# The feed-forward stage of a decoder layer: rows turned in mid-step, the load queue walked by steps, the slot table built two steps later

## The chip, the cores and the metric

The kernel runs on one core of one Trainium2 chip. The metric is the time of one execution in device microseconds. The engines are TensorE (PE; its weight loads are listed apart as PEld), VectorE (DVE), ScalarE (ACT), GpSimd (POOL) and SyncE (SP), which here only issues DMAs. Each engine works through its own list of instructions in order; they meet only at semaphores.

## The reference

The layer is `x + attention(norm(x))`, then `x + cross_attention(norm(x), ctx)`, then `x + ffn(norm(x))`, on x of 4 x 512 tokens x 512 channels in float32. The change touches only the last part:

```python
logits = xf @ gate_w.T                      # 2048 tokens, 8 experts
probs = softmax(logits)
topk_p, topk_i = top_k(probs, 2)
comb = (one_hot(topk_i, 8) * topk_p[..., None]).sum(1)
h = silu(xf @ w1[e].T) * (xf @ w2[e].T)     # 352 wide, every expert e
y = einsum(h @ w3[e].T, comb)               # weighted by comb
sh = silu(xf @ sw1.T) * (xf @ sw2.T) @ sw3.T   # shared expert, 704 wide
return y + sh
```

The kernel does not compute every expert for every token: it sorts the tokens by the two experts that each picked, and runs each expert on its own tokens alone.

## The kernel before, in words

**Tiles and steps.** The 16 tiles of 128 tokens all pass the shared expert, which is cut in two halves of 352 columns. The routed tokens fill up to 39 tiles of 128 rows. `ffn_steps` (L271) lays all this out as 71 steps: 22 steps for the first 11 tiles of the shared expert (two steps a tile), 39 routed steps, 10 steps for the last 5 tiles of the shared expert. A step is one tile of rows against one block of weights (w1, w2 and w3 of 352 columns). The routed tiles lie in 24 slots, 15 of two tiles and 9 of one; a slot uses one block of weights, which the slot table `slot_i` names. The steps are numbered from 0, so the routed ones are 22 to 60.

**What a step does.** TensorE computes in float32 by three products of split numbers (high times high, low times high, high times low). `hidden(i)` (L1175) is 12 matmuls for w1 into bank H1, then 12 for w2 into H2. Then come `turn_hidden(i-1)` (three transposes of the gated hidden rows of the step before), `turn_x` (L1140: four transposes of the rows of the next step's tile, whenever the next step starts a new tile) and `results(i-2)` (nine matmuls with w3). In steps 0 to 3 three tiles of router logits are turned and multiplied in between (`turn_for_logits`, `logits`).

**What surrounds it.** ScalarE (loop at L1418) makes the high halves: `high_w` of the next block's w1 and w2 in the step before that block's first, `high_x` of the turned rows, `high_hidden`, `high_w` of w3, besides `silu` and the copy of routed results (`take_result`). VectorE (loop at L1753) makes the low halves in the same manner: `low_w(0)`, `gated` (silu times the w2 product), `low_w(1)`, `low_hidden`, `low_x` (L1615), `low_w(2)`, then sums. `hidden(i+1)` of a new tile waits for `low_x` of that tile. A turn writes one of two banks in the order of the list `TURNS` (L332) and waits until the bank's last turn has been split or copied.

**Routing.** In step 4 VectorE picks the experts, in step 6 (`RANK_STEP`) it computes each token's place (`places`) and behind it the table of slots (`slots`). GpSimd then scatters the token rows to `rows_x` in DRAM by 32 indirect DMAs.

**The load queue.** SP reads the slot table (`value_load`), and issues the loads of weights into a ring of three buffers (`load_piece`, L627: w1 when the last step with the old block has its w1 product, s_h1; w2 likewise, s_h2; w3 when that step's result is in, s_y, which PE reaches two steps later), the loads of sorted rows into four buffers (`take_rows`, L656, when the rows before in that buffer are turned, s_ft) and the stores of routed results (`keep_rows`, L662, s_ya). The order of this list is by slots (L692 to L705): for slot s the w1 and w2 of load s+4, the rows, the w3 of load s+4, the stores of slot s-1. At the end GpSimd gathers the stored rows back when all are stored, and VectorE adds them (`mix`).

Of the kernel before, what the change touches and what calls it, by code (L numbers as in the profile page):

```python
# [246 lines left out]
N_ROUTED = (TOP * BATCH * SEQ - EXPERTS) // P + EXPERTS  # L247
# [58 lines left out]
def tiles_of(s):  # L306

    return [routed(FFN[i].x) for i in range(LOAD_FIRST[2 + s], LOAD_LAST[2 + s] + 1)]
# [12 lines left out]
def logits_in(i):  # L321

    first = min(TILES, EARLY_LOGITS + STEP_LOGITS * i)
    return range(first, min(TILES, first + STEP_LOGITS))


def turns_of(i):

    return [x for x in range(N_Y) if X_FIRST[x] == i + 1]
# [1 line left out]

TURNS = [("g", 0), ("x", 0)] + [("g", t) for t in range(1, EARLY_LOGITS)]  # L332
for step_n in range(N_FFN):
    TURNS += [("g", t) for t in logits_in(step_n)] + [("x", x) for x in turns_of(step_n)]
LAST_LOGITS = max(i for i in range(N_FFN) if len(logits_in(i)))
PICK_STEP = LAST_LOGITS + 1
RANK_STEP = PICK_STEP + 2
# [30 lines left out]
def build(nc, x, ctx_in, w_qkv_t, w_proj_t, gate_t, w1_t, w2_t, w3_t, kinds, out):  # L368
# [11 lines left out]
    with ExitStack() as whole:  # L380
# [229 lines left out]
        def _(sp):  # L610
# [16 lines left out]
            def load_piece(which, load):  # L627


                buf = load % RING  # L630
                if 2 <= load < 2 + N_SLOT:
                    col = COLUMN[load - 2]
                    block = sp.value_load(slot_i[0:1, col:col + 1], min_val=0, max_val=EXPERTS - 1)
                else:
                    block = EXPERTS + (load if load < 2 else load - 2 - N_SLOT)
                if load >= RING:
                    last = LOAD_LAST[load - RING]
                    if which < 2:
                        sp.wait_ge((s_h1, s_h2)[which], last + 1)
                    else:  # L640
                        sp.wait_ge(s_y, last + 1)
                if which < 2:
                    sp.dma_start(w12_raw[buf][:, :, which, :], (w1_v, w2_v)[which][:, :, bass.ds(block * WIDE, WIDE)])\
                        .then_inc(s_wd[which][buf], 16)
                else:
                    sp.dma_start(w3_raw[buf][:, :, :], w3_t[bass.ds(block * WIDE, WC * P), :]
                                 .rearrange("(i p) n -> p i n", p=P)).then_inc(s_wd[which][buf], 16)
# [8 lines left out]
            def take_rows(q):  # L656

                if q >= 4:
                    sp.wait_ge(s_ft, HEAD_TILES + q - 4 + 1)
                sp.dma_start(mixed[:, q % 4, :], rows_x[row_of(q):row_of(q) + P, :]).then_inc(s_xr[q % 4], 16)  # L660

            def keep_rows(q):  # L662

                sp.wait_ge(s_ya, q + 1)
                sp.dma_start(rows_y[row_of(q):row_of(q) + P, :], y_s[:, q % Y_RING, :]).then_inc(s_ys[q % Y_RING], 16)
# [20 lines left out]
                load_piece(which, 2)  # L686
            for q in range(2, 4):
                take_rows(q)
            for which in range(3):
                load_piece(which, 3)  # L690
            taken, kept = 4, 0
            for s in range(N_SLOT):  # L692

                for which in range(2):
                    load_piece(which, s + 4)
                while taken < N_ROUTED and taken - 4 <= tiles_of(s)[-1]:
                    take_rows(taken)
                    taken += 1

                load_piece(2, s + 4)  # L700
                if s >= 1:
                    for q in tiles_of(s - 1):
                        keep_rows(q)
            for q in tiles_of(N_SLOT - 1):
                keep_rows(q)  # L705
            for b in range(2):
                sp.wait_ge(s_mix, TOP * TOK_TILES * (b + 1))
                sp.dma_start(out_v[b], res[:, b * TOK_TILES:(b + 1) * TOK_TILES, :]).then_inc(s_out, 16)
# [186 lines left out]
        def _(pe):  # L895
# [244 lines left out]
            def turn_x(n):  # L1140

                bank = bank_of_turn("x", n)
                if routed(n) is not None:
                    q = routed(n)
                    pe.wait_ge(s_xr[q % 4], 16 * (q // 4) + 16)
                    src = mixed[:, q % 4, :]
                elif n < HEAD_TILES:
                    src = fn_all[:, n, :]
                else:
                    pe.wait_ge(s_fn, TILES + TAIL_TILES)  # L1150
                    src = fn[:, tile_of(n) - HEAD_TILES, :]
                turn_row(bank, src).then_inc(s_ft, 1)
# [22 lines left out]
            def hidden(i):  # L1175

                step = FFN[i]
                buf, xb = step.load % RING, step.x % 2
                first = LOAD_FIRST[step.load] == i
                if X_FIRST[step.x] == i:  # L1180
                    pe.wait_ge(s_fl, step.x + 1)
                for k in range(2):
                    if first:
                        pe.wait_ge((s_b1, s_b2)[k], step.load + 1)
                    if i:

                        pe.wait_ge((s_si, s_hd)[k], i)
                    products(pe, ps[:, (H1, H2)[k], 0:WIDE],
                             [(f[:, xb, c, :], w[buf][:, c, k, :])
                              for w, f in ((w12h, x_h), (w12l, x_h), (w12h, x_l)) for c in range(KC)])\  # L1190
                        .then_inc((s_h1, s_h2)[k], 1)

            def turn_hidden(i):

# [35 lines left out]
            for i in range(N_FFN):  # L1230
                hidden(i)
                for t in logits_in(i):
                    turn_for_logits(t)
                    if t > logits_in(i)[0]:
                        logits(t - 1)
                if i:
                    turn_hidden(i - 1)
                if len(logits_in(i)):
                    logits(logits_in(i)[-1])
                for n in turns_of(i):  # L1240
                    turn_x(n)
                if i >= 2:
                    results(i - 2)
                if i == RANK_STEP:
                    ranks()
# [6 lines left out]
        def _(act):  # L1252
# [132 lines left out]
            def silu(i):  # L1385

                act.wait_ge(s_h1, i + 1)
                if i >= 2:

                    act.wait_ge(s_ht, i - 1)  # L1390
                act.activation(hid[:, i % 2, :], ps[:, H1, 0:WIDE], ACT.Silu).then_inc(s_si, 1)
# [26 lines left out]
            for i in range(N_FFN):  # L1418
                ahead = FFN[i + 1].load if i + 1 < N_FFN and LOAD_FIRST[FFN[i + 1].load] == i + 1 else None
                if ahead is not None:  # L1420
                    high_w(0, ahead)
                silu(i)
                for t in logits_in(i):
                    take_for_logits(t)
                if ahead is not None:
                    high_w(1, ahead)
                if i:
                    high_hidden(i - 1)
                for n in turns_of(i):
                    high_x(n)  # L1430
                if i and LOAD_FIRST[FFN[i].load] == i:
                    high_w(2, FFN[i].load)
                if i >= 2 and routed(FFN[i - 2].y) is not None:
                    take_result(FFN[i - 2].y)
                if i == PICK_STEP:
                    act.wait_ge(s_lb, 1)
                    act.activation(gprob[:, :, :], logit[:, :, :], ACT.Exp).then_inc(s_la, 1)
# [4 lines left out]
        def _(dve):  # L1442
# [310 lines left out]
            for i in range(N_FFN):  # L1753
                ahead = FFN[i + 1].load if i + 1 < N_FFN and LOAD_FIRST[FFN[i + 1].load] == i + 1 else None
                if ahead is not None:
                    low_w(0, ahead)
                gated(i)
                if ahead is not None:
                    low_w(1, ahead)
                if i == 0:  # L1760
                    roots(dve, count, norm, TILES - TOK_TILES, TOK_TILES, s_pow, 3 * BATCH)
                for t in logits_in(i + 1):
                    normal_row(fn_all[:, t, :], t)
                if i:
                    low_hidden(i - 1)
                for n in turns_of(i):
                    low_x(n)
                if i and LOAD_FIRST[FFN[i].load] == i:
                    low_w(2, FFN[i].load)
                if i >= 2 and FFN[i - 2].closes and routed(FFN[i - 2].y) is None:  # L1770
                    add_result(FFN[i - 2].y)
                if i == PICK_STEP:
                    softmax_and_picks()
                if i == RANK_STEP:
                    places()
                    slots()
                if TAIL_AT - 1 - TAIL_TILES <= i < TAIL_AT - 1:
                    normal_row(fn[:, i - (TAIL_AT - 1 - TAIL_TILES), :], HEAD_TILES + i - (TAIL_AT - 1 - TAIL_TILES))
                for n in range(mixed_before(i), mixed_before(i + 1)):
                    mix(n)  # L1780
# [45 lines left out]
```

## Time and profile before

| | |
|---|---|
| median of 3 runs | 1998.1 us (1997.7 to 2000.79) |
| the profiled execution's own time | 2000.77 us |
| its span, first to last instruction | 1999.0 us |
| mean granted TensorE clock | 0.973 |
| busy: PE / DVE / ACT / POOL | 1869.6 / 1086.7 / 968.9 / 261.8 us (94 / 54 / 48 / 13% of the span) |
| DMA | 131.64 MB, mean 66 GB/s |

The busy times are sums over stages that differ: attention to about 940 us, cross attention to about 1460 us, the feed-forward stage from there to the end. In the slices of the page the DMA engines are busy to six tenths or more only in the last eight slices (bar one short peak), where the routed weights and rows are moved. Idle time of an engine costs something only where the end of the kernel hangs on it, so the stage has to be read by its own waits.

### The profile page before, as it was taken

To read this page: it belongs to the slowest core of one execution; us is meant where nothing else is said; L and a number is where in the kernel's file an instruction comes from. 1 tells how busy PE (TensorE), PEld (TensorE's weight loads), DVE (VectorE), ACT (ScalarE), POOL (GpSimd) and SP (SyncE) were. 2 spreads that over 40 slices of the span, in tenths; PEclk is the share of its full clock that TensorE was granted. 3 is DMA by queue.
4 is the path that set the end of the run, shared out by engine and by line. 5 is a ranking of instruction groups with operands and counts; after the bars stand their busy time and mean duration, and the time that the engine had idled before them with its cause. 6 is when DMAs were issued, how large, how long until landed. Compare 5 with 4: busy or idle time off the path is not lost. (4 is left out here: it accounts for less than half of the span.)

```text
span 1999.0 us, 28767 instructions
## 1 busy us (share of the span) xinstructions
PE 1869.6 (94%) x9769; PEld 1315.3 (66%) x9769; DVE 1086.7 (54%) x2253; ACT 968.9 (48%) x1789; POOL 261.8 (13%) x751
## 2 busy tenths in 40 slices
PE   6999989999999989998899998998989999999998
PEld 4677667776677667765444443443378998888887
DVE  7433433342433433455777776778754236566656
ACT  3443434443433434333677766676642126566651
POOL 1000000000000000041242242433000500000014
PEclk9999989999899999999999998999989999999999
DMA  3000010000000000000000060000010427767666
GB/s 137 32 1 1 22 33 1 1 1 23 33 1 1 22 0 1 1 11 0 1 6 1 1 230 26 0 0 1 1 46 14 167 85 278 259 251 267 247 210 221
DMA packets 73393, 131.64 MB, mean 66 GB/s; under 512 B 4512, under 2 KB 35232, under 8 KB 73248
## 3 DMA queue, kind: packets, MB, share of 16 engines
q1 hardware_dynamic: 68128, 113.01, 16.0%
q0 software_dynamic: 5120, 16.78, 2.5%
q8 instruction: 80, 1.31, 0.3%
q14 instruction: 65, 0.53, 0.1%
HBM read 96.75 MB, written 33.03 MB: 65 GB/s over the span
## 5 line engine op out<-in xcount | busy, mean ns | idle before, releaser
L1519 DVE TENSOR_REDUCE xmax<-ps 128x1 f32<-128x512 f32 x512 | 328.9, 685 | 112.0 <-PE ps L1085 104.7
L1348 ACT ACTIVATE xp<-ps 128x1024 f32<-128x1024 f32 x256 | 262.9, 1029 | 139.8 <-PE ps L1096 135.9
L1281 ACT ACTIVATE probs<-ps,nmax 128x128 f32<-128x128 f32 (+3 forms) x256 | 135.5, 529 | 313.9 <-DVE nmax L1495 313.1
L1495 DVE TENSOR_REDUCE nmax<-ps 128x1 f32<-128x128 f32 (+3 forms) x256 | 126.0, 492 | 237.7 <-PE ps L927 232.0
L1085 PE MATMUL ps<-k,q 64*128 64x512 f32 x496 | 218.1, 480 | 33.8 <-DVE xmax L1519 33.8
L1085 PEld LDWEIGHTS ps<-k,q 64*128 64x128 f32 x496 | 86.2, 187 | 201.2 <-DVE xmax L1519 163.3
L927 PE MATMUL ps<-k_t,q_t 128*128 128x128 f32 (+3 forms) x512 | 200.7, 475 | 0.0
L1096 PE MATMUL ps<-q3m,k 64*128 64x512 f32 x512 | 182.3, 453 | 0.0
L149 PE MATMUL ps<-ident,probs 128*128 128x128 f32 x704 | 129.1, 289 | 44.2 <-DVE probs L1503 28.2
L1006 PE MATMUL ps<-pt,v_s 128*128 128x128 f32 (+3 forms) x512 | 159.5, 457 | 2.7 <-ACT pt L1319 2.5
L149 PEld LDWEIGHTS ps<-ident,probs 128*128 128x128 f32 x704 | 90.7, 147 | 103.3 <-issue 67.2
L1107 PE MATMUL ps<-xp,vx 128*32 128x512 f32 x1024 | 140.3, 622 | 1.4 <-issue 1.3
L143 PE MATMUL ps<-w12h,x_h 128*128 128x352 f32 x568 | 120.0, 334 | 16.8 <-DVE x_l L1617 16.8
L143 PE MATMUL ps<-xh,wh 128*128 128x512 f32 x384 | 128.9, 457 | 2.1 <-DVE wl L1475 2.1
L736 POOL TENSOR_TENSOR rstd<-ve,half 128x4 f32<-128x4 f32 x9 | 11.2, 1248 | 876.1 <-DVE ve L162 876.1
L1006 PEld LDWEIGHTS ps<-pt,v_s 128*128 128x128 f32 x512 | 87.5, 200 | 57.9 <-ACT pt L1319 32.4
L1548 DVE TENSOR_TENSOR al<-ps,ah 128x512 fp32r<-128x512 f32 x64 | 44.3, 691 | 140.5 <-ACT ah L1324 140.5
L143 PEld LDWEIGHTS ps<-w12h,x_h 128*128 128x128 f32 x568 | 97.1, 193 | 32.3 <-DVE x_l L1617 28.7
L143 PE MATMUL ps<-w12h,x_l 128*128 128x352 f32 x568 | 116.3, 327 | 0.0
L143 PE MATMUL ps<-w12l,x_h 128*128 128x352 f32 x568 | 116.1, 327 | 0.0
L1635 DVE TENSOR_TENSOR hid<-ps,hid 128x352 f32<-128x352 f32 x71 | 37.2, 524 | 143.5 <-PE ps L143 143.4
L1553 DVE TENSOR_TENSOR res<-ps,res 128x512 f32<-128x512 f32 x64 | 44.2, 691 | 123.2 <-PE ps L143 123.2
(179 smaller groups left out, 3425.2 us busy)
## 6 DMA issues: line engine op xcount, KB each, us to landing
w_raw<-in_w_t SPq DMA_DIRECT2D x56, 704.0 KB, 7.5
w_raw<-in_w_t SPq DMA_DIRECT2D x28, 768.0 KB, 5.7
rows_x<-w_raw SPq DMA_DIRECT2D x1, 9984.0 KB, 30.2
mixed<-rows_x SPq DMA_DIRECT2D x39, 256.0 KB, 7.8
rows_y<-y_s SPq DMA_DIRECT2D x39, 256.0 KB, 5.8
w_raw<-in_w_qkv_t SPq DMA_DIRECT2D x4, 1536.0 KB, 6.7
res<-in_x SPq DMA_DIRECT2D x4, 1024.0 KB, 12.2
w_raw<-in_w_proj_t SPq DMA_DIRECT2D x4, 1024.0 KB, 5.1
```

Source lines behind the costliest of these rows:

```text
L143: last = pe.matmul(dst, lhs, rhs, start=(n == 0), stop=(n == len(pairs) - 1))
L149: return pe.matmul(dst, src, ident, start=True, stop=True, is_transpose=True)
L927: pe.matmul(ps[:, S_BANK + u % 2, 0:w], q_t[:, b % 2, h, i * P:w], k_t[:, b % 2, 0:w], start=False, stop=True, skip_group_check=True).then ...
L1006: ins = pe.matmul(ps[:, O_BANK + h % 2, j * P:], v_s[:, b % 2, j, :], pt[:, j, j * P:], start=(j == TOK_TILES - 1), stop=True, skip_group_ ...
L1085: pe.matmul(ps[:, XS + op[1] % 2, :], q3[half_of(h), (kv + 1) % 2, h // 2, i * P:(i + 1) * P], k3[half_of(h), (kv + 1) % 4, :], start=True ...
L1096: ins = pe.matmul(ps[:, XST + 2 * (t % 2) + h % 2, :], k3[half_of(h), kv % 4, t * P:(t + 1) * P], q3m[half_of(h), pair, :], start=True, st ...
L1107: ins = pe.matmul(ps[VW * h:VW * (h + 1), XO, :], vx[:, before % 4, j, :], xp[:, (kv - 1) % 2, h, j, :], start=(j == 0), stop=(j == TOK_TI ...
L1281: act.activation(probs[:, u % 4, 0:w], ps[:, S_BANK + u % 2, 0:w], ACT.Exp, bias=nmax[:, u % 4:u % 4 + 1], accum_out=rsum[:, u % 4:u % 4 + ...
L1348: act.activation(xp[:, kv % 2, 2 * pair:2 * pair + 2, t, :], ps[:, XST + 2 * (t % 2):XST + 2 * (t % 2) + 2, :], ACT.Exp, scale=X_SCALE).th ...
L1495: dve.tensor_reduce(nmax[:, u % 4:u % 4 + 1], ps[:, S_BANK + u % 2, 0:w], AX_X, ALU.max, negate=True).then_inc(s_max, 1)
L1519: dve.tensor_reduce(xmax[:, slot, i, h:h + 1], ps[:, bank + u % 2, :], AX_X, ALU.max, negate=True).then_inc(s_xmax, 1)
L1548: dve.tensor_tensor(al[:, op[1] % QPG, :], ps[:, O_BANK + op[1] % 2, :], ah[:, op[1] % QPG, :].bitcast(F32), ALU.subtract).then_inc(s_al, 1)
```

## The change

The transposes of the next tile's rows move from behind `turn_hidden` to the middle of `hidden`, between the w1 and the w2 product; `high_x` and `low_x` move up accordingly on ScalarE and VectorE, and the list `TURNS` is ordered to match. The load queue's loop runs over steps: in pass i come the rows whose buffer is freed by step i's turn, the w1 and w2 of the load whose old block has step i as its last, the w3 of the load whose old block had step i-2 as its last, and the stores of step i-2. `slots` is built in step 8. The arithmetic is the same.

```diff
--- before.py
+++ after.py
@@ -331,7 +331,7 @@
 
 TURNS = [("g", 0), ("x", 0)] + [("g", t) for t in range(1, EARLY_LOGITS)]
 for step_n in range(N_FFN):
-    TURNS += [("g", t) for t in logits_in(step_n)] + [("x", x) for x in turns_of(step_n)]
+    TURNS += [("x", x) for x in turns_of(step_n)] + [("g", t) for t in logits_in(step_n)]
 LAST_LOGITS = max(i for i in range(N_FFN) if len(logits_in(i)))
 PICK_STEP = LAST_LOGITS + 1
 RANK_STEP = PICK_STEP + 2
@@ -686,23 +686,22 @@
                 load_piece(which, 2)
             for q in range(2, 4):
                 take_rows(q)
-            for which in range(3):
-                load_piece(which, 3)
-            taken, kept = 4, 0
-            for s in range(N_SLOT):
-
-                for which in range(2):
-                    load_piece(which, s + 4)
-                while taken < N_ROUTED and taken - 4 <= tiles_of(s)[-1]:
-                    take_rows(taken)
-                    taken += 1
-
-                load_piece(2, s + 4)
-                if s >= 1:
-                    for q in tiles_of(s - 1):
+            for i in range(N_FFN + 2):
+
+
+                for q in range(4, N_ROUTED):
+                    if X_FIRST[HEAD_TILES + q - 4] == i + 1:
+                        take_rows(q)
+                for load in range(RING, N_LOAD):
+                    if LOAD_LAST[load - RING] == i:
+                        load_piece(0, load)
+                        load_piece(1, load)
+                for load in range(RING, N_LOAD):
+                    if LOAD_LAST[load - RING] == i - 2:
+                        load_piece(2, load)
+                for q in range(N_ROUTED):
+                    if X_LAST[HEAD_TILES + q] == i - 2:
                         keep_rows(q)
-            for q in tiles_of(N_SLOT - 1):
-                keep_rows(q)
             for b in range(2):
                 sp.wait_ge(s_mix, TOP * TOK_TILES * (b + 1))
                 sp.dma_start(out_v[b], res[:, b * TOK_TILES:(b + 1) * TOK_TILES, :]).then_inc(s_out, 16)
@@ -1189,6 +1188,10 @@
                              [(f[:, xb, c, :], w[buf][:, c, k, :])
                               for w, f in ((w12h, x_h), (w12l, x_h), (w12h, x_l)) for c in range(KC)])\
                         .then_inc((s_h1, s_h2)[k], 1)
+                    if k == 0:
+
+                        for n in turns_of(i):
+                            turn_x(n)
 
             def turn_hidden(i):
 
@@ -1237,8 +1240,6 @@
                     turn_hidden(i - 1)
                 if len(logits_in(i)):
                     logits(logits_in(i)[-1])
-                for n in turns_of(i):
-                    turn_x(n)
                 if i >= 2:
                     results(i - 2)
                 if i == RANK_STEP:
@@ -1420,14 +1421,14 @@
                 if ahead is not None:
                     high_w(0, ahead)
                 silu(i)
+                for n in turns_of(i):
+                    high_x(n)
                 for t in logits_in(i):
                     take_for_logits(t)
                 if ahead is not None:
                     high_w(1, ahead)
                 if i:
                     high_hidden(i - 1)
-                for n in turns_of(i):
-                    high_x(n)
                 if i and LOAD_FIRST[FFN[i].load] == i:
                     high_w(2, FFN[i].load)
                 if i >= 2 and routed(FFN[i - 2].y) is not None:
@@ -1754,6 +1755,8 @@
                 ahead = FFN[i + 1].load if i + 1 < N_FFN and LOAD_FIRST[FFN[i + 1].load] == i + 1 else None
                 if ahead is not None:
                     low_w(0, ahead)
+                for n in turns_of(i):
+                    low_x(n)
                 gated(i)
                 if ahead is not None:
                     low_w(1, ahead)
@@ -1763,8 +1766,6 @@
                     normal_row(fn_all[:, t, :], t)
                 if i:
                     low_hidden(i - 1)
-                for n in turns_of(i):
-                    low_x(n)
                 if i and LOAD_FIRST[FFN[i].load] == i:
                     low_w(2, FFN[i].load)
                 if i >= 2 and FFN[i - 2].closes and routed(FFN[i - 2].y) is None:
@@ -1773,6 +1774,7 @@
                     softmax_and_picks()
                 if i == RANK_STEP:
                     places()
+                if i == RANK_STEP + 2:
                     slots()
                 if TAIL_AT - 1 - TAIL_TILES <= i < TAIL_AT - 1:
                     normal_row(fn[:, i - (TAIL_AT - 1 - TAIL_TILES), :], HEAD_TILES + i - (TAIL_AT - 1 - TAIL_TILES))
```

## Rows read from the trace of the kernel before

**Rows 1.** Windows: length, busy us by engine, PE clock, DMA share, GB/s.

```profile
1556.20:1626.00 69.80, 69.80 (x414) 65.57 (x413) 18.29 (x32) 13.29 (x28) 22.13 (x23) 1.00 0.26 99
...
1643.40:1931.40 288.00, 275.59 (x1598) 250.65 (x1598) 189.05 (x200) 178.32 (x232) 0.00 (x0) 0.99 0.72 255
...
1931.40:1983.30 51.90, 51.90 (x306) 48.59 (x306) 33.79 (x53) 11.74 (x23) 30.79 (x31) 1.00 0.66 210
```

**Rows 2.** Timeline of ScalarE: one step's silu each (start us, us).

```profile
1540.84 0.47 ACT L1391 ACTIVATE hid<-ps 128x352 f32<-128x352 f32 x1 [4.25 <-PE ps L143]
...
1564.99 0.47 ACT L1391 ACTIVATE hid<-ps 128x352 f32<-128x352 f32 x1 [3.44 <-PE ps L143]
...
1571.25 0.47 ACT L1391 ACTIVATE hid<-ps 128x352 f32<-128x352 f32 x1 [3.54 <-PE ps L143]
...
1577.96 0.47 ACT L1391 ACTIVATE hid<-ps 128x352 f32<-128x352 f32 x1 [3.44 <-PE ps L143]
...
1636.09 0.47 ACT L1391 ACTIVATE hid<-ps 128x352 f32<-128x352 f32 x1 [2.27 <-PE ps L143]
...
1643.42 0.46 ACT L1391 ACTIVATE hid<-ps 128x352 f32<-128x352 f32 x1 [4.07 <-PE ps L143]
...
1931.42 0.47 ACT L1391 ACTIVATE hid<-ps 128x352 f32<-128x352 f32 x1 [1.14 <-PE ps L143]
```

**Rows 3.** Timeline of PEld: steps' starts that waited (idle us, releaser).

```profile
1493.56 0.63 PEld L143 LDWEIGHTS ps<-w12h,x_h 128*128 128x128 f32 x4 [1.64 <-DVE x_l L1617]
...
1548.20 0.66 PEld L143 LDWEIGHTS ps<-w12h,x_h 128*128 128x128 f32 x4 [3.05 <-DVE x_l L1617]
...
1641.18 0.63 PEld L143 LDWEIGHTS ps<-w12h,x_h 128*128 128x128 f32 x4 [0.79 <-DVE x_l L1617]
...
1662.96 0.62 PEld L143 LDWEIGHTS ps<-w12h,x_h 128*128 128x128 f32 x4 [1.22 <-DVE x_l L1617]
...
1922.95 0.62 PEld L143 LDWEIGHTS ps<-w12h,x_h 128*128 128x128 f32 x4 [0.79 <-DVE x_l L1617]
```

**Rows 4.** Waits of PEld in the stage: total us, times, longest us.

```profile
PEld ps L143 <- DVE x_l L1617: 28.7, 28, 3.1
```

**Rows 5.** Timeline of VectorE in one routed step.

```profile
1695.15 0.53 DVE L1635 TENSOR_TENSOR hid<-ps,hid 128x352 f32<-128x352 f32 x1 [0.96 <-PE ps L143]
...
1695.59 1.61 DVE L1629 TENSOR_TENSOR w12l<-w_raw,w12h 128x1408 fp32r<-128x1408 f32 x1
...
1697.12 0.55 DVE L1639 TENSOR_TENSOR hl<-ps,hh 128x384 fp32r<-128x384 f32 x1
...
1697.59 0.68 DVE L1617 TENSOR_TENSOR x_l<-ps,x_h 128x512 fp32r<-128x512 f32 x1
```

**Rows 6.** Timeline: SP's issues of a late load, ScalarE's wait for it.

```profile
1705.49 0.37 SPq L646 DMA_DIRECT2D w_raw<-in_w_t  x1
...
1708.34 1.75 SPq L643 DMA_DIRECT2D w_raw<-in_w_t  x2
...
1715.90 1.37 ACT L1380 CAST w12h<-w_raw 128x1408 fp32r<-128x1408 f32 x1 [3.26 <-DMA w_raw<-in_w_t]
```

**Rows 7.** Waits of SP on results: total us, times, longest us.

```profile
SPq L646 <- PE ps L1220: 147.9, 21, 14.8
```

**Rows 8.** Timeline of VectorE: slot table's first operation, and the one behind it.

```profile
1544.23 0.35 DVE L1732 TENSOR_TENSOR grid_s<-number,ends 128x192 f32<-128x192 f32 x1
...
1546.58 0.52 DVE L1635 TENSOR_TENSOR hid<-ps,hid 128x352 f32<-128x352 f32 x1
```

**Rows 9.** Timeline of the load queue: the first loads of sorted rows.

```profile
1586.98 0.81 SPq L660 DMA_DIRECT2D mixed<-rows_x  x2
```

**Rows 10.** DMA issues: sorted rows' loads, count, KB, us to landing.

```profile
mixed<-rows_x SPq DMA_DIRECT2D x39, 256.0 KB, 7.8
```

**Rows 11.** Windows, as in rows 1: two short stretches around 1500 us.

```profile
1493.50:1497.50 4.00, 3.94 (x15) 3.94 (x16) 1.76 (x2) 1.12 (x2) 0.00 (x0) 0.58 0.00 0
...
1514.20:1518.00 3.80, 3.80 (x14) 3.20 (x15) 1.25 (x2) 0.64 (x2) 0.00 (x0) 0.56 0.00 0
```

## The prediction, made before the changed kernel was run

> **What bounds the kernel now.** I read the stage by four views: busy time by stretch, the silu of each step as a clock of the steps, what TensorE waited for, and the load queue. Everything before the feed-forward stage is left alone, so its 1460 us stay.
>
> In the shared tiles and in the last tiles TensorE is busy without a gap (69.80 of 69.80 us and 51.90 of 51.90) at full clock [rows 1]. There the steps show what TensorE alone needs: 6.71 us for a step behind which a tile was turned (1571.25 to 1577.96), 6.26 without a turn (1564.99 to 1571.25) [rows 2]. So four turns cost 0.45 us. Nothing can be gained in these stretches by removing waits.
>
> In the routed steps TensorE has gaps: 275.59 busy of 288.0 us, while VectorE has 189.05 and ScalarE 178.32 [rows 1]. Over these 40 steps that is 4.7 and 4.5 us a step, both under 6.71. The gaps stand at the start of steps, and one thing ends them all: `x_l`, the low half of the newly turned rows. The weight loads waited for it 28 times, 28.7 us in all [rows 4]. From 1641.18 to 1922.95 there are 25 such waits: 21 of 0.78 or 0.79 us and four longer ones, 1.22 to 3.1 us [rows 3, 4]. The other three stand in steps 2, 6 and 8.
>
> The short wait is a chain on VectorE: `gated` starts at 1695.15, then `low_w(1)`, `low_hidden`, and `x_l` only at 1697.59, ending at 1698.27 [rows 5]. The start of the next step waits for this although the rows were turned long before. A longer wait has a late load as well: SP could issue a w3 load at 1705.49 only, after waiting for a result, the w1 and w2 loads behind it in the list went out at 1708.34, and ScalarE stood 3.26 us until they had landed at 1715.90, 7.5 us after issue [rows 6]. SP waited 147.9 us for results in 21 waits, up to 14.8 us [rows 7], with later loads behind it.
>
> **The change part by part.**
>
> *Turn in mid-step.* The count of instructions stays: four turns on TensorE, one `high_x`, one `low_x` per tile. On TensorE the turns move past the second product, `turn_hidden` and, in steps 1 and 3, the logits. A step still costs 6.71 us if one more switch between 352-wide and 128-wide matmuls is free. The existing three are: 24 products, three hidden turns and nine result matmuls fill 6.26 us with no gap [rows 1, 2]. I bound an extra one by -0.03 and +0.03 us, at most 1.6 us over 54 turned tiles, and take 0. On VectorE `low_x` (0.68 us [rows 5]) stands ahead of `gated` and waits for `high_x`, which stands right behind silu. Counted from the end of the w1 product: turns 0.45, `high_x` to about 1.2, `low_x` to about 1.9 us. The second product ends at 0.45 plus about 1.9, so `gated` waits no longer than before. Then `x_l` is ready about 4.4 us before the next step wants it. What is late next is the first half of the weight split, which VectorE finishes before the second product ends (in the step shown it is done ahead of `gated` at 1695.15 [rows 5]), and `low_w(1)`, needed only for the next step's second product. Cover is thus about 4 us. One turn gets close to what it reads: that of the first of the last tiles, in step 60, needs the rows that VectorE normalizes at the end of step 59; before, it came about 2.5 us later. A miss there would be paid once, by a microsecond or two.
>
> *Queue by steps.* The same loads and stores, in the order in which their conditions come true. Blocks are used over one or two steps, and never two single ones in a row; a block's buffer is free in the middle of a step L and ScalarE wants the new w1 at the start of step L+3 or later. That leaves 2.5 steps, 16.8 us, against 7.5 to land [rows 6]. Rows are asked for in the middle of one step and turned in the middle of the fourth step after, 26.8 us against 7.8 [rows 10]. I take all late loads as gone. The stage then moves its bytes in 267.8 instead of 288 us, at 274 instead of 255 GB/s, where 255 took a share of 0.72 [rows 1]. That cover is enough. The w3 loads keep their condition and their place in time.
>
> *Slot table two steps later.* The table takes 2.35 us of VectorE (1544.23 to 1546.58 [rows 8]) ahead of `gated` of step 7, whose step's `x_l` TensorE waited for 3.05 us [rows 3]. In step 8 nothing is turned, and the next turn is in step 9, so I cost it at nothing; if that cover were gone it would cost 2.35 us. Its reader, SP, also waits for the sorted rows, whose first load goes out at 1586.98 [rows 9], some 30 us after step 8.
>
> *The sum.* Intervals between silus, before against needed:
> - Steps 23 to 62: 1643.42 to 1931.42 is 288.0 us [rows 2]. Needed are 39 x 6.71 + 6.26 = 267.9. Gain 20.1. Of these, 20 short waits make 20 x 0.62 = 12.4 (a step with one takes 7.33 us, 1636.09 to 1643.42, against 6.71 [rows 2]); the late loads are the rest, 7.7.
> - Step 22: 7.33 against 6.71, gain 0.6.
> - Steps 8 to 10: 1540.84 to 1564.99 is 24.15 us [rows 2], needed 6.71 + 6.26 + 6.71 = 19.68. Gain 4.5, part of it a spell at half clock that follows the stall.
> - Step 2: a wait of 1.64 us [rows 3], worth about 1.5. Behind it TensorE ran 4.0 us at a granted clock of 0.58 [rows 11], which cost 4.0 x 0.42 = 1.7. If that goes too the gain is 3.2. But step 3's stretch of logits is followed by the same spell, 0.56 over 3.8 us, and there is no wait ahead of it [rows 11], so I take 1.5 and keep 3.2 as the upper end. The low end is -0.2: the spell could fall one step later and cost as much there.
> - Step 6: the third of the three waits outside the stretch, shorter than the two shown [rows 3]; between 0 and 0.6 like a short one, taken at 0.2.
>
> The Trainium skill ("TensorE: Matmul & The Clock Gate", Part 1) says that the clock follows how busy TensorE has recently been, in windows that run free of the kernel. By it the half-clock spells in steps 2 and 3 may come and go from one program to the next; both gone would make the sum 3.2 us larger.
>
> Sum: 20.1 + 0.6 + 4.5 + 1.5 + 0.2 = 26.9 us. The tail has no waits on the moved operations [rows 1] and follows its steps unchanged. Against the profiled execution's 2000.77 us that gives 1973.9; this execution is 2.67 us above the median of the runs, 1998.1, and so the median should be 1998.1 - 26.9 = 1971.2, rounded to 1971.
>
> **The rivals.**
>
> *Loads still late.* The queue is still in order, and in pass i it waits at s_y and s_ya, which come at a step's end. If these hold the next pass's loads, only the x_l part is gained: 26.9 - 7.7 = 19.2, so 1979. For it: waits of up to 14.8 us are there now [rows 7]. Against: all conditions of a pass come true within about one step, so the next pass starts at most a step late, with 2.5 steps of cover.
>
> *Another chain in the place of x_l.* ScalarE and VectorE each have steps with all three weight splits. If these keep a single-block step at 7.33 us, the 21 short waits stay: 26.9 - 13.0 = 13.9, so 1984. For it: VectorE's row of operations fills most of such a step [rows 5]. Against: the mean load of 4.7 us a step [rows 1].
>
> *Slower: TensorE stands in mid-step for rows.* A turn now has the second product, `gated` and everything else of the step behind it. If the rows have not landed, each routed step waits w, and the gain is lost when 39 w passes 26.9, w above 0.69 us. With w = 1.0 the time is 1998.1 - 26.9 + 39 = 2010. It needs landing plus queueing over 27.5 us, against 7.8 measured [rows 10]; only a queue held for three steps would do it.
>
> *No effect.* If x_l was not the true releaser and the weights came at the same moment, 1998. Against it: starts without a late load wait nearly the same 0.79 us 21 times [rows 3].
>
> **How the numbers follow.** Forecast 0.74; loads late 0.10; other chain 0.08; no effect 0.03; mid-step stall 0.05. The forecast's own range is 1966 (both half-clock spells gone, and a little) to 1975. To hold 8 in 10 I stretch it to 1983, over the late loads and part of the other chain. Faster by over 0.2% (4 us, about what a measurement can tell): 0.92; within: 0.03; slower: 0.05.
>
> **What would show it.** Silus 6.71 us apart through steps 23 to 61; no wait of weight loads for x_l; w1 and w2 issues in the middle of the step before the buffer's reuse with no ScalarE wait on their landing; step 8 without a 3 us gap. Steps that stay at 7.3 speak for the other chain, single long steps for late loads, and a TensorE wait on the loaded rows for the slower rival.

## The result, and the profile after

The changed kernel takes 1973.46 us (median of 6 runs, 1971.82 to 1974.16), against 1999.85 us for the kernel before (now median of 6 runs). The ratio is 0.9868, 95% interval 0.9856 to 0.9881: 26.4 us less. The forecast was 26.9 us less and 1971; most of the 2.5 us between 1971 and 1973.46 is the median of before, which further runs raised from 1998.1 to 1999.85.

The profiled executions start the feed-forward stage up to 5 us apart, for reasons that lie in the attention stages, which no kernel here touches. So traces are compared below by the length of the stage alone, from ScalarE's first copy of turned rows to the end of the span. Before:

```profile
1462.62 0.59 ACT L1365 COPY xg<-ps 128x512 f32<-128x512 f32 x1 [3.62 <-PE ps L149]
```

After:

```profile
1464.01 0.59 ACT L1366 COPY xg<-ps 128x512 f32<-128x512 f32 x1 [3.62 <-PE ps L149]
```

Before it is 1999.0 - 1462.62 = 536.4 us, after 1973.6 - 1464.01 = 509.6 us: 26.8 us less. A second profile of the changed kernel (e9 below) gives 509.6 again. So this measure resolves tenths as long as TensorE's spells at half clock, of 1 to 3 us, fall in the same places; where they do not, the text says so.

TensorE's gaps in the routed steps are gone, as the windows of the changed kernel show. They answer to [rows 1] and [rows 11]; the columns are the same (in the second line PE is busy 268.73 of 269.00 us, clock 1.00, DMA share 0.78):

```profile
1560.00:1629.00 69.00, 69.00 (x405) 64.33 (x404) 18.82 (x32) 14.46 (x28) 18.84 (x20) 1.00 0.36 130
1638.00:1907.00 269.00, 268.73 (x1598) 250.91 (x1597) 190.38 (x200) 179.94 (x232) 0.00 (x0) 1.00 0.78 269
1907.00:1959.00 52.00, 52.00 (x306) 48.61 (x305) 33.27 (x52) 11.77 (x23) 30.80 (x31) 1.00 0.65 208
1493.50:1497.50 4.00, 4.00 (x27) 3.98 (x27) 2.09 (x3) 1.46 (x2) 0.00 (x0) 1.00 0.00 0
1512.20:1519.70 7.50, 7.50 (x28) 6.63 (x28) 1.25 (x2) 0.48 (x1) 0.00 (x0) 0.54 0.00 0
```

Step 2 now runs at full clock, and step 3's spell at half clock is twice as long (7.5 us at 0.54 against 3.8 us at 0.56 [rows 11]).

The silus of steps 7, 10, 21, 22, 60, 61 and 62 on ScalarE answer to [rows 2]:

```profile
1540.33 0.47 ACT L1392 ACTIVATE hid<-ps 128x352 f32<-128x352 f32 x1 [4.25 <-PE ps L143]
...
1560.05 0.47 ACT L1392 ACTIVATE hid<-ps 128x352 f32<-128x352 f32 x1 [3.55 <-PE ps L143]
...
1631.29 0.46 ACT L1392 ACTIVATE hid<-ps 128x352 f32<-128x352 f32 x1 [2.27 <-PE ps L143]
...
1638.02 0.46 ACT L1392 ACTIVATE hid<-ps 128x352 f32<-128x352 f32 x1 [3.55 <-PE ps L143]
...
1893.59 0.46 ACT L1392 ACTIVATE hid<-ps 128x352 f32<-128x352 f32 x1
...
1900.77 0.47 ACT L1392 ACTIVATE hid<-ps 128x352 f32<-128x352 f32 x1
...
1907.03 0.47 ACT L1392 ACTIVATE hid<-ps 128x352 f32<-128x352 f32 x1 [1.33 <-PE ps L143]
```

Steps 23 to 62 take 1907.03 - 1638.02 = 269.0 us instead of 288.0. Of TensorE's waits in the stage, the 28 for `x_l` [rows 4] have no successor. Two of the largest that are left, at the start and the end of the stage, stood there before as well (2.3 and 2.0 us); the last line, a matmul's wait in step 60, is new. First the weight loads' waits, then that of the matmuls:

```profile
PEld ps L149 <- DVE res L1603: 2.3, 1, 2.3
PEld ps L1223 <- DVE hl L1640: 2.0, 1, 2.0
```

```profile
PE ps L149 <- DVE fn L1461: 0.3, 1, 0.3
```

One routed step of the changed kernel shows the new order. From its timeline: `x_h` on ScalarE, `x_l` on VectorE, SP's issue of the next w1 and w2, `gated`, `low_w(1)`, and the next step's first weight load. `x_l` ends at 1687.17, 2.2 us before it is wanted at 1689.36; before, the same chain ended after the need [rows 5]:

```profile
1685.43 0.59 ACT L1373 CAST x_h<-ps 128x512 fp32r<-128x512 f32 x1
...
1686.49 0.68 DVE L1618 TENSOR_TENSOR x_l<-ps,x_h 128x512 fp32r<-128x512 f32 x1
1686.52 0.81 PE L143 MATMUL ps<-w12h,x_l 128*128 128x352 f32 x4
1686.53 1.55 SPq L643 DMA_DIRECT2D w_raw<-in_w_t  x2
...
1687.36 0.52 DVE L1636 TENSOR_TENSOR hid<-ps,hid 128x352 f32<-128x352 f32 x1 [0.19 <-PE ps L143]
...
1687.81 1.61 DVE L1630 TENSOR_TENSOR w12l<-w_raw,w12h 128x1408 fp32r<-128x1408 f32 x1
...
1689.36 0.74 PEld L143 LDWEIGHTS ps<-w12h,x_h 128*128 128x128 f32 x4
```

The load queue waits for results only 60.6 us, at most 6.2 at a time (147.9 and 14.8 before [rows 7]):

```profile
SPq L646 <- PE ps L1223: 60.6, 25, 6.2
```

It does not wait less in all: its waits at the stores (L665) rose from 13.3 to 55.4 us and those at the rows (L660) from 7.6 to 52.4, none over 6.4. ScalarE waits for no landing in the stage any more; before:

```profile
ACT w12h L1380 <- DMA w_raw<-in_w_t: 11.8, 7, 3.5
```

Where the 26.8 us of the stage went, by the silus (before to after, us):

| stretch | before | after | gain | forecast |
|---|---|---|---|---|
| start to silu of step 4 | 58.0 | 56.4 | 1.7 | 1.5 |
| to step 7 | 20.2 | 20.0 | 0.2 | 0.2 |
| steps 8 to 10 | 24.15 | 19.72 | 4.4 | 4.5 |
| steps 11 to 21 | 71.1 | 71.2 | -0.1 | 0 |
| step 22 | 7.33 | 6.73 | 0.6 | 0.6 |
| steps 23 to 62 | 288.0 | 269.0 | 19.0 | 20.1 |
| steps 63 to 70 | 51.8 | 52.0 | -0.1 | 0 |
| after the last silu | 15.7 | 14.6 | 1.1 | 0 |

### The profile page after: what moved, and what is told of

Read it like the earlier page. It is cut to its first block, busy times and chain, and to the rows that moved or that the text cites. A ratio compares the mean times of both kernels' runs of the same rounds, so it can differ in the third digit from the quotient of the medians.

```text
span 1973.6 us, 28767 instructions
## 1 busy us (share of the span) xinstructions
PE 1861.8 (94%) x9769; PEld 1314.4 (67%) x9769; DVE 1087.4 (55%) x2253; ACT 971.2 (49%) x1789; POOL 262.2 (13%) x751
## 4 chain that ended last, share of the span: by engine, by line
PE 82%; DVE 11%; issue 3%; ACT 2%; POOL 1%; DMA 0%; DVEq 0%; ACTq 0%; POOLq 0%
PE ps L143 36%; PE ps L149 11%; PE ps L1005 8%; PE ps L1223 7%; PE ps L1084 6%; PE ps L926 6%; PE ps L1106 5%; DVE xmax L1520 3%; PE ps L1095 2%; DVE stats L156 1%; DVE nmax L1496 1%; PE ps L1159 1%; DVE xo L1597 1%; DVE al L1549 1%; ACT ah L1325 1%
## 5 line engine op out<-in xcount | busy, mean ns | idle before, releaser
L1504 DVE TENSOR_SCALAR probs<-probs,rinv 128x128 f32<-128x128 f32 (+3 forms) x256 | 105.7, 413 | 9.1
L1320 ACT COPY pt<-ps 128x128 f32<-128x128 f32 (+3 forms) x256 | 108.8, 425 | 3.2 <-PE ps L149 3.2
```

## The experiments

Times are medians; the kernel before ran beside each set, with medians of 1999.83 (e1 to e4), 1997.65 (e5 to e8) and 1999.92 (e9 to e12), and each ratio is to its own. The last column is the length of the stage in the profiled execution.

| run | what it is | median us | ratio to before (95%) | stage us |
|---|---|---|---|---|
| before | | 1999.85 | | 536.4 |
| changed | | 1973.46 | 0.9868 (0.9856 to 0.9881) | 509.6 |
| e1 | turn in mid-step alone | 1976.66 | 0.9887 (0.9871 to 0.9904) | 512.8 |
| e2 | queue by steps alone | 1994.52 | 0.9973 (0.9962 to 0.9983) | 529.6 |
| e3 | table later alone | 1993.88 | 0.9975 (0.9966 to 0.9985) | 530.4 |
| e4 | changed, table early | 1976.08 | 0.9877 (0.9860 to 0.9893) | 511.6 |
| e5 | before, splits reordered | 1979.89 | 0.9912 (0.9895 to 0.9928) | 515.1 |
| e6 | changed, loads late | 1973.77 | 0.9881 (0.9865 to 0.9898) | 511.4 |
| e7 | changed, logits later | 1974.69 | 0.9885 (0.9869 to 0.9902) | 509.5 |
| e8 | changed, last rows early | 1971.92 | 0.9868 (0.9852 to 0.9885) | 509.2 |
| e9 | changed, again | 1972.38 | 0.9864 (0.9847 to 0.9880) | 509.6 |
| e10 | changed, queue by slots | 1973.55 | 0.9867 (0.9851 to 0.9884) | 509.7 |
| e11 | e8, logits 1 and 2 | 1973.51 | 0.9866 (0.9850 to 0.9883) | 509.1 |
| e12 | e8, logits 4 and 2 | 1972.42 | 0.9862 (0.9845 to 0.9878) | 510.2 |

The theory was that three separate causes add up: `x_l` late on VectorE, loads late in the queue, the table ahead of step 8. The main rival was that they overlap. The first three runs take the parts singly; the fourth undoes one of them.

**e1, the turn alone.** The part of the diff on TensorE, ScalarE, VectorE and `TURNS`, without the others.

> Only the turn moves to mid-step; the load queue walks by slots and the slot table stands in step 6, as before. Theory (three separate causes that add up): the short waits for x_l go in all steps (20 x 0.62 + 0.6), late loads stay (about 7.7 us), the gap at step 8 shrinks but stays at 1 to 2 us, since low_x now stands ahead of gated but behind the table. About 15 us faster than before, steps with late loads still 8 to 10 us. Rival (the late loads are measured against the steps: shorter steps make them later): gain of 10 us or less, more and longer waits of ScalarE for landings than the 7 of before. Rival (x_l only looked like the releaser): no gain.

Measured: 23 us faster, more than the theory's 15. ScalarE still waits 10.2 us for six landings, nearly the 11.8 us of before:

```profile
ACT w12h L1382 <- DMA w_raw<-in_w_t: 10.2, 6, 3.7
```

Yet steps 23 to 62 take 1905.93 - 1636.93 = 269.0 us, what they take with all three parts. The late loads cost nothing once the turn has moved, so the causes overlap, and the first rival (later loads) falls too. What is missing to the whole change is the gap at step 8, now 8.68 us from silu to silu against 6.73, and 1.2 us after the last silu.

**e2, the queue alone.** The diff's loop over steps in the load queue, nothing else.

> Only the load queue walks by steps; turn and table as before. Theory: ScalarE's waits for landed weights go, the four long starts of steps shrink to 0.79, all short waits for x_l stay at 0.79 and steps at 7.33: about 8 us faster than before. Rival (the queue was never the cause; a longer wait just added x_l and another wait): within 2 us of before. Rival (all waits came from the queue): about 20 us faster, steps at 6.71.

Measured: 5.3 us faster. Waits of the weight loads between 1640 and 1925 us:

```profile
PEld ps L143 <- DVE x_l L1616: 18.9, 24, 0.8
```

That is as the theory said: ScalarE waits for no landing in this stretch, and all `x_l` waits there are now the short one, 0.8 us. Steps 23 to 62 take 1923.14 - 1640.72 = 282.4 us, 5.6 less than before, where the forecast had 7.7. The other 1.1 us of the stage lie after the last silu.

**e3, the table alone.**

```diff
                 if i == RANK_STEP:
                     places()
+                if i == RANK_STEP + 2:
                     slots()
```

> Only the slot table moves to step 8. Theory: the table's 2.35 us leave the chain ahead of low_x in step 7, the wait at step 8 falls from 3.05 to about 0.7 us and the half-clock spell behind it goes: 3 to 4 us faster than before. Rival (places alone fills the cover): the wait stays near 3 us, no gain.

Measured: 6 us faster, more than expected. The weight loads' wait at step 8:

```profile
1546.12 0.63 PEld L143 LDWEIGHTS ps<-w12h,x_h 128*128 128x128 f32 x4 [0.71 <-DVE x_l L1617]
```

0.71 us instead of 3.05 [rows 3], and no half-clock spell behind it: step 8 takes 7.25 us instead of 10.87, step 9 6.26 instead of 6.58. These 3.9 us are the table's, as the theory has it. The rest of the stage's 6.0 us lies where the change does nothing: ahead of step 0 (silu 2.8 us sooner), in steps 1 to 4 (1.2 us longer) and after the last silu (1.1 us shorter), where half-clock spells fell elsewhere, and in steps 23 to 62, with their late loads (0.6 us longer). So in this execution the gain beyond the 3 to 4 us expected is not the table's.

**e4, the changed kernel with the table early.** The same line undone in the changed kernel.

> The changed kernel with the slot table back in step 6, behind places. Theory: low_x of step 7 comes 2.35 us later than in the changed kernel, where it had little more than that in hand less places; TensorE waits 1 to 2 us at step 8, with or without a half-clock spell: 1 to 4 us slower than the changed kernel. Rival (with low_x ahead of gated the table is hidden anyway): same as the changed kernel.

Measured: the stage is 2.05 us longer than the changed kernel's. The whole of it is one wait:

```profile
1547.21 0.62 PEld L143 LDWEIGHTS ps<-w12h,x_h 128*128 128x128 f32 x4 [2.15 <-DVE x_l L1618]
```

Step 8 takes 8.70 instead of 6.73 us, without a half-clock spell behind it. So of the 3.9 us that moving the table saves alone, 2.0 are left where the turn has moved as well.

**e10 and e9, the queue undone, and the measure for it.** The diff's queue loop replaced by the old one over slots, all else as changed; e9 is the changed kernel itself.

> The changed kernel with the load queue by slots again. Theory (formed from the turn alone: with the turn in mid-step a late load delays silu but not the next step, so the queue's order is worth nothing): within 1 us of the changed kernel, though ScalarE waits about 10 us for landings. Rival (the prediction's 7.7 us for late loads): 7 to 8 us slower than the changed kernel.

> The changed kernel, unchanged, as the measure for the three beside it: some 26 us faster than before.

Measured: stage 509.65 against 509.62 us, medians 1973.55 against 1972.38, overlapping. The queue's order is worth nothing in the changed kernel, though the loads are late again; ScalarE's waits for landings and, from the timeline about step 32, how one is made up:

```profile
ACT w12h L1382 <- DMA w_raw<-in_w_t: 9.3, 5, 3.7
```

```profile
1697.89 0.47 ACT L1393 ACTIVATE hid<-ps 128x352 f32<-128x352 f32 x1
...
1704.94 1.37 ACT L1382 CAST w12h<-w_raw 128x1408 fp32r<-128x1408 f32 x1 [1.67 <-DMA w_raw<-in_w_t]
...
1706.22 0.46 ACT L1393 ACTIVATE hid<-ps 128x352 f32<-128x352 f32 x1
...
1707.89 0.68 DVE L1619 TENSOR_TENSOR x_l<-ps,x_h 128x512 fp32r<-128x512 f32 x1
...
1709.05 0.75 PEld L143 LDWEIGHTS ps<-w12h,x_h 128*128 128x128 f32 x4
...
1711.41 0.47 ACT L1393 ACTIVATE hid<-ps 128x352 f32<-128x352 f32 x1 [0.75 <-PE ps L143]
```

The w1 half is awaited for 1.67 us, silu stands behind it in ScalarE's list and comes 8.33 us after the last one. But `x_l` still ends at 1708.57, half a microsecond before the next step starts on time, without a wait, and the next silu follows after 5.19 us: 13.52 for two steps. Before, in the same place, `high_x` stood behind `high_w(1)` and `high_hidden`, and `x_l` behind `low_w(1)`, so that every delay went through to the step's start (steps 32 and 33 took 9.90 and 8.11 us).

**e5, the order of the splits alone.** TensorE's list as before; ScalarE and VectorE take the rows earlier:

```diff
@@ ScalarE
-                if ahead is not None:
-                    high_w(1, ahead)
                 if i:
                     high_hidden(i - 1)
                 for n in turns_of(i):
                     high_x(n)
+                if ahead is not None:
+                    high_w(1, ahead)
@@ VectorE
                 gated(i)
+                for n in turns_of(i):
+                    low_x(n)
                 if ahead is not None:
                     low_w(1, ahead)
...
-                for n in turns_of(i):
-                    low_x(n)
```

> The kernel before, TensorE's list, queue and slot table untouched; only ScalarE takes high_hidden and high_x ahead of high_w(1), and VectorE low_x right behind gated, ahead of low_w(1). Theory A (the order on VectorE is what cost the time, not where TensorE turns): x_l is ready about 0.5 us before the results end, the short waits go, steps 6.71: 13 us faster or more; where a load is late, high_x still stands behind it and the long steps stay, so less than the 23 us of the turn alone: about 1985. Theory B (only the turn in mid-step can make x_l early enough): the waits stay above 0.5 us in most steps, within 4 us of before.

Measured: 18 to 20 us faster, theory A, and more of it than expected. Steps 23 to 62 take 1910.74 - 1641.52 = 269.2 us with the turn in its old place and the old queue. One step's timeline: `gated`, `x_h` on ScalarE, `x_l` at once, `low_w(1)` behind it, TensorE's next start in between and without a wait:

```profile
1690.34 0.53 DVE L1635 TENSOR_TENSOR hid<-ps,hid 128x352 f32<-128x352 f32 x1 [0.33 <-PE ps L143]
...
1691.10 0.59 ACT L1372 CAST x_h<-ps 128x512 fp32r<-128x512 f32 x1
...
1691.72 0.69 DVE L1617 TENSOR_TENSOR x_l<-ps,x_h 128x512 fp32r<-128x512 f32 x1 [0.86 <-ACT x_h L1372]
...
1692.76 0.74 PEld L143 LDWEIGHTS ps<-w12h,x_h 128*128 128x128 f32 x4
...
1692.99 1.62 DVE L1629 TENSOR_TENSOR w12l<-w_raw,w12h 128x1408 fp32r<-128x1408 f32 x1 [0.58 <-ACT w12h L1380]
```

So in the routed steps the position on VectorE's and ScalarE's lists is the cause, and TensorE's mid-step turn is one way to it. The turn's place itself pays mainly in the first steps: up to silu 9 this kernel is 5.6 us longer than the changed one (81.34 against 75.76 us from silu 0), in step 2, where the turn, and so `x_l`, comes behind three tiles of logits (11.97 against 9.03), and in step 8, where `x_l` waits behind the table, with a half-clock spell behind it in steps 8 and 9. In the routed steps one late load still holds `x_l` up here, for 1.8 us at the start of step 33, after ScalarE had stood 3.29 us for it; e1 and e10, with the same queue, had waits of ScalarE of up to 3.7 us and none of TensorE behind them.

**e6, loads two passes later.** In the changed kernel:

```diff
-                    if LOAD_LAST[load - RING] == i:
+                    if LOAD_LAST[load - RING] == i - 2:
                         load_piece(0, load)
                         load_piece(1, load)
```

> The changed kernel with every w1 and w2 load of the ring issued two passes later, together with that buffer's w3. Theory (with the turn in mid-step a late load costs only what exceeds about 4 us behind ScalarE's wish): loads land about 3 us after ScalarE wants them in the loads with four steps between, ScalarE waits there some 17 times, and a step loses 0 to 1 us each: 0 to 15 us slower than the changed kernel, middle 1979. Rival (loads are hidden anyway, by a margin of steps): same as the changed kernel and no waits for landings.

Measured: the stage is 1.8 us longer, at the low end of the theory. ScalarE's waits for landings and TensorE's for `x_l` between 1633 and 1905 us:

```profile
ACT w12h L1381 <- DMA w_raw<-in_w_t: 28.8, 20, 3.2
```

```profile
PEld ps L143 <- DVE x_l L1618: 1.9, 1, 1.9
```

20 waits of together 28.8 us, against 7 of together 11.8 before, cost one wait of 1.9 us on TensorE. The rival is out as well: loads are not hidden by steps; it is their lateness that is hidden. The middle of the expectation, 1979, was too high.

**e7, e11, e12, the half-clock spells.** `EARLY_LOGITS, STEP_LOGITS = 4, 3` becomes 1, 3 in e7, and with the last rows early 1, 2 in e11 and 4, 2 in e12.

> The changed kernel with 1 instead of 4 tiles of logits ahead of step 0; the other 15 in steps 0 to 4, three a step; picks, places and table one step later. Theory (the stretch ahead of step 0 is sparse and runs at half clock): hidden(0) starts some 5 us earlier, and three tiles of logits cost some 4 us later at full clock, 1.45 us each: 1 to 4 us faster than the changed kernel. Rival (step 0 then waits for its split weights, and the half-clock spell only moves): same, or slower by up to 2 us.

> The changed kernel with the last rows early, and 1 tile of logits ahead of step 0, then two a step over steps 0 to 7. Theory (half-clock spells come where logits fill most of a step): two tiles a step leave the clock full in steps 0 to 7, the sparse stretch ahead of step 0 is some 5 us shorter: 3 to 6 us faster than the changed kernel. Rival (the spells only move, as with three a step): within 1.5 us. Places and table four steps later: if the sorted rows come too late for step 22, slower.

> The same with 4 tiles of logits ahead of step 0, and two a step over steps 0 to 5. Theory: the spell in step 3 (about 3 us) goes, the one ahead of step 0 stays: 2 to 4 us faster than the changed kernel. Rival: the spell moves, within 1.5 us.

Measured: stages of 509.5, 509.1 and 510.2 us; all medians within 1.3 us of the changed kernel's. The rivals hold: hidden(0) does start sooner in e7 and e11 (silu 0 comes 8.0 us after the stage's start instead of 13.6), but nearly all that is saved is given back by step 8. The spells move: in e11 TensorE has 0.74 of the clock from 1485 to 1490 and 0.67 from 1520 to 1525, in e12 0.73 from 1495 to 1500 and 0.77 from 1515 to 1520. No arrangement tried here keeps the clock full.

**e8, the last rows early.** In the changed kernel `TAIL_AT - 1 - TAIL_TILES <= i < TAIL_AT - 1` and the two indices behind it become `TAIL_AT - 2`.

> The changed kernel with the rows of the last five tiles normalized one step earlier. Theory: the 7.18 us interval at step 61 is the turn of step 60 waiting for the last of these rows, and goes to 6.72: 0.5 us faster, under what the times can tell, but plain in the trace. Rival (the wait is for something else of step 60): 7.18 stays.

Measured: the silus of steps 60 and 61,

```profile
1891.12 0.46 ACT L1392 ACTIVATE hid<-ps 128x352 f32<-128x352 f32 x1
...
1897.86 0.47 ACT L1392 ACTIVATE hid<-ps 128x352 f32<-128x352 f32 x1
```

lie 6.74 us apart instead of 7.18, and the stage is 0.43 us shorter. The medians cannot tell it from the changed kernel. No version here beats the changed kernel by more than the times resolve.

## Why the prediction came out, and where its steps missed

- **What bounds the stage** was read rightly: the starts of steps, released by `x_l`. e5 shows it most plainly, since nothing but that order was touched.
- **The turn's price.** TensorE's extra switch was taken as 0 within 0.03 us. The 38 routed steps before step 61 take 6.73 us in the mean (6.69 to 6.81), against 6.69 to 6.71 in the undisturbed ones of e5, where the turn stays in its old place: about 0.02 us a step. `x_l` is early by 2.2 us in the step shown and by 2.6 in the next, not by 4.4: the w1 product ends at 1684.96 and the next step starts 4.40 us later, so 4.4 is counted from there, and the prediction's own 1.9 us up to `x_l` have to come off. In the step shown `low_w(0)` stands ahead of `x_l` as well. The smaller cover held.
- **The late loads** are the step that missed. They stood in the sum as 7.7 us of their own, won by the queue, and as a rival that would leave 1979 if the queue failed. Both are wrong in mechanism: the queue undone costs nothing (e10), alone it brings 5.6 us (e2), the turn alone brings all 19.0 (e1). The total came out because the needed time of 6.71 us a step was right whatever removed the waits; splitting the difference into 20 short waits and a rest was arithmetic on one trace, where each late load showed through the same `x_l`. Each late start held a short wait too: with the queue in order (e2) there are 24 short ones, worth 282.4 - 267.9 = 14.5 us, which with the queue's 5.6 make the 20.1.
- **The short remainder**, 19.0 instead of 20.1 us, is the turn's price, 0.6 us over 38 steps against the 6.71 of the sum, and step 61. There the turn in step 60 waits for the last of the rows normalized in step 59, the one turn that the prediction called close; it cost 0.45 us (e8), less than the microsecond or two set for it.
- **The slot table** costs nothing in step 8, as said. The 4.4 us of steps 8 to 10 are not one part's: the table alone takes 3.9, the turn alone 2.5 (24.15 to 21.68 us, e1), and with the turn moved the table only 2.0 (e4).
- **The first steps.** 1.5 us were forecast as one wait gone and the spell kept, with -0.2 and 3.2 as ends. Both end mechanisms came true at once: step 2's spell is gone (steps 2 and 3 are 3.3 us shorter), and step 3's got longer (step 4 takes 1.6 us more). So it is luck that their sum, 1.7, is near 1.5. Both spells gone would by [rows 11] add 1.7 and 1.7 us, not 3.2 together.
- **After the last silu** 1.1 us came that nothing in the prediction named. Before, the last matmuls fell into a half-clock spell; in the changed kernel they don't. Nothing ties that to one of the three parts: e1, with the turn moved, has 15.8 us there as before, e2 and e3, with it in its old place, have 14.6. These 1.1 us make up for the 1.1 missing in steps 23 to 62, so the closeness of 26.8 to 26.9 is in part luck. TensorE's clock (last but two) in the last 4.5 us of its work, before:

```profile
1990.50:1995.00 4.50, 3.41 (x9) 2.24 (x9) 1.04 (x2) 0.00 (x0) 0.00 (x0) 0.72 0.00 0
```

After:

```profile
1966.00:1970.50 4.50, 2.37 (x9) 1.62 (x9) 1.95 (x4) 0.00 (x0) 0.00 (x0) 1.00 0.00 0
```

- **The rivals** of no effect, of another chain and of a mid-step stall did not happen: no silu of steps 23 to 60 comes over 6.81 us after the one before, and TensorE never waits for loaded rows.

## What to carry to other kernels

Where an engine takes its work in order, look for the operation that another engine wants next and what stands ahead of it in the list; moving it ahead of work with slack took 19 us here without touching a single duration. When two causes show through the same wait, undo them singly before giving each a price: here one fix took both, and the second was worth nothing beside it. And a late transfer is harmless as long as what it delays has slack: 28.8 us of ScalarE's waiting cost TensorE 1.9.

## What the runs showed of the hardware

TensorE's clock can fall to its lower level (1.2 instead of 2.4 GHz) with no wait over 0.24 us ahead of it. In the changed kernel the long spell (granted clock 0.54 from 1512.2 to 1519.7) follows a stretch in which TensorE was never idle for more than a quarter of a microsecond, but did transposes and 8-column logits matmuls; the three result matmuls of the last line run at half speed:

```profile
1509.58 1.06 PE L1159 MATMUL ps<-gate_s,xg 128*128 128x8 f32 x8 [0.24 <-ACT xg L1366]
1510.49 0.63 PE L149 MATMUL ps<-ident,fn_all 128*128 128x128 f32 x4
1510.96 0.96 PE L1159 MATMUL ps<-gate_s,xg 128*128 128x8 f32 x8
1511.78 0.53 PE L149 MATMUL ps<-ident,hid 128*128 128x128 f32 x3
1512.14 1.22 PE L1159 MATMUL ps<-gate_s,xg 128*128 128x8 f32 x8
1513.21 1.63 PE L1223 MATMUL ps<-w3h,hh 128*128 128x512 f32 x3
```

Three result matmuls take 0.94 us at full clock and 1.63 here. The Trainium skill ("TensorE: Matmul & The Clock Gate", Part 1) ties the clock to TensorE's recent activity; here it fell with no gap over 0.24 us ahead of it, and what made it fall was not tested by itself. The same first steps gave the same spells in the changed kernel and in e1, e4, e6, e8, e9 and e10 (steps 2 and 4 at 9.02 to 9.03 and 14.23 to 14.24 us in each), so the spells mostly repeat with the program. They need not: e3 has the program of before up to step 6, and its steps 2 and 4 took 13.19 and 11.06 us, against 11.98 and 12.62 before. Its stage began when that of e4 did (1464.42 and 1464.36 us), whose spells did not move; what moved those of e3 is open.
